# Routed experts: control by expert, all weight remainders on VectorE, and gathers in another order

**Trace summary.** One profiled execution on the slowest core, in us unless ns is written; L12 is line 12 of the kernel. 1 busy time (PEld: TensorE's weight loads), 2 busy tenths in 40 slices (PEclk: granted clock), 3 DMA queues, 4 the chain that ended last, 5 costly groups with the idle time before them and its releaser, 6 DMA issues. The chain is left out here.

```text
span 4223.6 us, 54057 instructions
## 1 busy us (share of the span) xinstructions
PE 4016.6 (95%) x17851; PEld 3242.7 (77%) x17852; DVE 2050.9 (49%) x2685; ACT 1917.2 (45%) x2451; POOL 1054.9 (25%) x989
## 2 busy tenths in 40 slices
PE   8999999999979999999999998999999999999997
PEld 6888888888768888888888886777777777777776
DVE  4222222222355555555555554555555565555654
ACT  3222222222167676766767665333334343434332
POOL 2010101010023000000000001544544555555553
PEclk9999999999999999999999998999999999999999
DMA  4121212121130100001000012655555555555552
GB/s 163 58 91 58 91 58 90 59 91 48 48 83 31 60 30 30 30 30 60 30 30 30 30 40 102 218 183 182 182 184 180 187 194 194 212 181 195 195 187 88
DMA packets 197685, 446.83 MB, mean 106 GB/s; under 512 B 19706, under 2 KB 36282, under 8 KB 193795
## 3 DMA queue, kind: packets, MB, share of 16 engines
q1 hardware_dynamic: 165170, 346.24, 22.9%
q0 software_dynamic: 32464, 99.94, 6.6%
HBM read 345.38 MB, written 104.68 MB: 107 GB/s over the span
## 5 line engine op out<-in xcount | busy, mean ns | idle before, releaser
L85 PE MATMUL gate<-xT,w_hi 128*128 128x512 f32 x1536 | 601.2, 391 | 2.6 <-DVE b2all L961 2.6
L87 PE MATMUL gate<-xT,w_lo 128*128 128x512 f32 x1536 | 600.5, 391 | 0.0
L86 PE MATMUL gate<-xT,w_hi 128*128 128x512 f32 x1536 | 598.2, 389 | 0.0
L1201 DVE TENSOR_TENSOR wlo<-raw,whi 128x2048 fp32r<-128x2048 f32 x128 | 488.1, 3813 | 23.1 <-ACT whi L1197 23.1
L1408 PE MATMUL tY<-whi,thT 128*128 128x512 f32 x1264 | 432.0, 412 | 31.0 <-DVE thT L1341 27.2
L521 DVE TENSOR_TENSOR h_act<-h_act,psU 128x512 f32<-128x512 f32 x128 | 88.0, 687 | 685.4 <-PE psU L87 685.3
L1197 ACT ACTIVATE whi<-raw 128x2048 fp32r<-128x2048 f32 x192 | 367.4, 1914 | 42.1 <-PE tU L87 22.7
L855 POOL COPY state<-hs 128x1 f32<-128x1 f32 x128 | 23.6, 184 | 1320.5 <-DVE hs L936 1320.5
L85 PEld LDWEIGHTS gate<-xT,w_hi 128*128 128x128 f32 x1536 | 289.0, 188 | 65.0 <-DVE b2all L961 4.2
L87 PEld LDWEIGHTS gate<-xT,w_lo 128*128 128x128 f32 x1536 | 288.8, 188 | 62.7
L86 PEld LDWEIGHTS gate<-xT,w_hi 128*128 128x128 f32 x1536 | 289.1, 188 | 62.1
(11 more groups left out here) (194 smaller groups left out, 8512.1 us busy)
## 6 DMA issues: line engine op xcount, KB each, us to landing
raw<-in_L_ffn_routed_gate_w SPq DMA_DIRECT2D x64, 1024.0 KB, 5.5
raw<-in_L_ffn_routed_up_w SPq DMA_DIRECT2D x64, 1024.0 KB, 5.1
raw<-in_L_ffn_routed_down_w SPq DMA_DIRECT2D x64, 1024.0 KB, 8.0
xT_dram<-xT SPq DMA_DIRECT2D x16, 2048.0 KB, 6.3
xT<-xT_dram SPq DMA_DIRECT2D x14, 2048.0 KB, 8.0
x_in<-in_L_attn_x SPq DMA_DIRECT2D x16, 1024.0 KB, 5.9
xs_dram<-x_in SPq DMA_DIRECT2D x16, 1024.0 KB, 4.4
ss_dram<-y_sb SPq DMA_DIRECT2D x64, 256.0 KB, 2.1
```

Of the source, the lines that this page charges most:

```text
L85: pe.matmul(out, w[0], x[0], start=start, stop=False)
L86: pe.matmul(out, w[0], x[1], start=False, stop=False)
L87: return pe.matmul(out, w[1], x[0], start=False, stop=stop)
L1201: eng.tensor_tensor(wlo[q][:], raw[q][:], whi[q][:], ALU.subtract).then_inc(wlo_done[q], 1)
```

**Old kernel.**

- time, median of 3 (lowest to highest): 4234.06 us (4233.11 to 4236.3)
- the profiled execution's own time: 4225.34 us
- its span: 4223.6 us
- mean granted TensorE clock: 0.986 of full speed
- busy: TensorE, VectorE, ScalarE, GpSimd: 95%, 49%, 45%, 25%
- routed sweep, TensorE's first use of a weight remainder: at 2620.6 us

**Reference program.**

```python
topk_ids = jnp.argmax(logits, axis=-1)            # one of 32 experts for a token
topk_val = jnp.max(logits, axis=-1)
xs = x * jax.nn.sigmoid(topk_val)[:, None]
order = jnp.argsort(topk_ids)
sorted_x = xs[order]
g = ragged_dot(sorted_x, routed_gate_w, tokens_per_expert)    # 512 -> 1024
u = ragged_dot(sorted_x, routed_up_w, tokens_per_expert)      # 512 -> 1024
d = ragged_dot(silu(g) * u, routed_down_w, tokens_per_expert) # 1024 -> 512
routed_out = d[argsort(order)]
# the whole: x + s * silu(shared_out + routed_out), s from the recurrence
```

**Patch.** Control: before, every tile reads its expert and whether the expert changes after it from two tables, which VectorE computes during the recurrence; after, a loop over the experts reads the first tile of this and of the next one, runs the tiles but the last without splits, and the last with them; the last expert has its own copy of the code. All six remainders are VectorE's, each with its place in the order of a tile, and the first expert's six stand ahead of the first tile. On GpSimd, ss and xr are gathered at the head of a tile, xg two tiles ahead, and the scatter stands at the tile's end and waits until the one before has landed. ScalarE forms the next x's high half before U1's. Semaphores that tested "from the second tile on" get one increment ahead.

```diff
-    BY_POOL = (U0, D0)
-        def tiles(eng, body, switches=True):
-            def one(t, e):
-                if not switches:
-                    return body(t, e, False)
-                s = eng.value_load(tile_switch[0:1, bass.ds(t, 1)], min_val=0, max_val=1)
-                with eng.If(s > 0):
-                    body(t, e, True)
-                with eng.Else():
-                    body(t, e, False)
...
+        def experts(eng, tile):
+            def expert(e, split):
+                t0 = eng.value_load(starts[0:1, bass.ds(e, 1)], min_val=0, max_val=NS - 1)
+                t1 = eng.value_load(starts[0:1, bass.ds(e + 1, 1)], min_val=1, max_val=NS)
+                with eng.If(t1 > t0 + 1):
+                    tile(t0, e, False)
+                    with eng.If(t1 > t0 + 2):
+                        tile(t0 + 1, e, False)
+                        with eng.If(t1 > t0 + 3):
+                            with eng.Fori(2, NT) as r:
+                                with eng.If(t1 > t0 + r + 1):
+                                    tile(t0 + r, e, False)
+                tile(t1 - 1, e, split)
+            with eng.Fori(0, E - 1) as e:
+                expert(e, True)
+            expert(E - 1, False)
...
 # GpSimd
+            def tile(t, e, split):
+                pool.tensor_copy(at_this[:], gather_at[:, bass.ds(t, 1)]).then_inc(at_this_done, 1)
+                pool.wait_ge(at_this_done, t + 1)
+                settle(pool, settled)
+                fetch(ss[:], ss_dram, at_this[:], ss_loaded)
+                fetch(xr[:], x_rows, at_this[:], xr_loaded)
+                pool.wait_ge(xg_loaded, (t + 2) * 16)
...
+                pool.wait_ge(turned_x, t + 2)
+                settle(pool, settled)
+                fetch(xg[:], xs_dram, at_next[:], xg_loaded)
                 pool.wait_ge(yo_done, t + 1)
                 settle(pool, settled)
+                pool.wait_ge(out_stored, (t + 1) * 16)
...
-                if switch:
-                    split_lo(pool, U0, e + 1)
-                    split_lo(pool, D0, e + 1)
...
 # ScalarE
                 hi(G1)
+                x_hi(t + 1)
                 hi(U1)
                 h_hi(1)
-                x_hi(t + 1)
                 hi(D0)
...
 # VectorE
-            lo(G0, 0)
+            split_lo(dve, G0, 0)
             x_lo(0)
-            lo(G1, 0)
+            for q in (U0, G1, U1, D0, D1):
+                split_lo(dve, q, 0)
...
+                lo(G0)
                 h_mul(0)
-                nxt(G0)
+                lo(U0)
                 h_lo(0)
                 h_mul(1)
-                nxt(G1)
+                lo(G1)
+                x_lo(t + 1)
                 h_lo(1)
-                x_lo(t + 1)
-                nxt(U1)
+                lo(U1)
...
                 dve.tensor_tensor(zb[:], psY[:], ss[:, 0:D], ALU.add).then_inc(z_done, 1)
+                lo(D0)
...
                 dve.tensor_tensor(yo[:], yo[:], xr[:], ALU.add).then_inc(yo_done, 1)
-                nxt(D1)
+                lo(D1)
```

More of the change, by code:

```diff
@@ L30 @@
 EPS = 1e-5
-GROUP = 8
 class Shapes:
@@ L49, in __init__ @@
         self.NS = self.NT + self.E
-        self.GROUPS = -(-(self.NS - 1) // GROUP)
-        self.PLACES = 1 + self.GROUPS * GROUP
 class Kit:
@@ L713, in recurrence_sweep @@
 def recurrence_sweep(nc, z, xT, xT_dram, W1, b1s, W2, b2, i0, ss_dram, slot, token, tok_dram, first_tile,
-                     tile_expert, tile_switch):
+                     starts):
     KD, NB, D, B, NCH = z.KD, z.NB, z.D, z.B, z.NCH
@@ L742, in recurrence_sweep @@
         state = k.sb("state", [P, NB])
[L743 to L746, removed]
         i1 = k.sb("init_sigmoid", [P, NB])
@@ L782, in recurrence_sweep @@
         b2_mm = k.sem("b2_mm")
-        places = k.sem("places")
+        starts_done = k.sem("starts_done")
         table_written = k.sem("table_written")
@@ L848, in _ @@
             pool.memset(tiny[:], TINY).then_inc(rows_set, 1)
-            pool.iota(iota_t[:], [[1, L]], base=0, channel_multiplier=0,
-                      allow_small_or_imprecise_dtypes=True).then_inc(places, 1)
             def tail(U, kb):
@@ L963, in _ @@
             lo(1)
[L965 to L985, removed]
+            dve.tensor_copy(starts[:], first_tile[0:1, :]).then_inc(starts_done, 1)
             def body(u0, seq, first):
@@ L1011, in body @@
                         output(seq * CPS + n // NB - 1)
-                    if first:
-                        for e in range(n * (E + 1) // UPS, (n + 1) * (E + 1) // UPS):
-                            count_starts(e)
             sequences(dve, body)
@@ L1019, in _ @@
             output(NCH - 1)
-            finish_places()
+            dve.wait_ge(starts_done, 1)
         @block.tensor
@@ L1076, in _, with routed_sweep @@
             outputs(B * UPS - 1, UPS - 1, NCH - 1)
-def routed_sweep(nc, z, x, rgw, ruw, rdw, xs_dram, ss_dram, tok_dram, tile_expert, tile_switch,
-                 ident, out):
-    KD, NI, D, E, NS, T = z.KD, z.NI, z.D, z.E, z.NS, z.T
+def routed_sweep(nc, z, x, rgw, ruw, rdw, xs_dram, ss_dram, tok_dram, starts, ident, out):
+    KD, NI, D, E, NS, NT, T = z.KD, z.NI, z.D, z.E, z.NS, z.NT, z.T
     HALF = z.I // 2
@@ L1111, in routed_sweep @@
         clipped = k.sb("clipped", [P, NS])
-        gather_at = k.sb("gather_at", [P, z.PLACES + 1], I32)
-        scatter_at = k.sb("scatter_at", [P, z.PLACES], I32)
+        gather_at = k.sb("gather_at", [P, NS + NT + 2], I32)
+        scatter_at = k.sb("scatter_at", [P, NS + NT + 2], I32)
         at_next = k.sb("at_next", [P, 1], I32)
@@ L1125, in routed_sweep @@
         wlo_done = [k.sem(f"wlo_done{q}") for q in range(PARTS)]
-        used = [k.sem(f"used{q}") for q in range(PARTS)]
         settled = k.sem("settled")
@@ L1131, in routed_sweep @@
         table = k.sem("table")
-        at_done = k.sem("at_done")
-        at_out_done = k.sem("at_out_done")
         xg_loaded = k.sem("xg_loaded")
+        xr_loaded = k.sem("xr_loaded")
         ss_loaded = k.sem("ss_loaded")
-        xr_loaded = k.sem("xr_loaded")
         out_stored = k.sem("out_stored")
@@ L1140, in routed_sweep @@
         xlo = k.sem("txlo")
+        at_next_done = k.sem("at_next_done")
+        at_this_done = k.sem("at_this_done")
+        at_out_done = k.sem("at_out_done")
+        zs_done = k.sem("zs_done")
+        yo_done = k.sem("yo_done")
+        hhi = [k.sem(f"thhi{n}") for n in range(2)]
+        used = [k.sem(f"used{q}") for q in range(PARTS)]
         sg_done = [k.sem(f"tsg_done{n}") for n in range(2)]
@@ L1143, in routed_sweep @@
         turned_h = [k.sem(f"turned_h{n}") for n in range(2)]
-        hhi = [k.sem(f"thhi{n}") for n in range(2)]
         hlo = [k.sem(f"thlo{n}") for n in range(2)]
         z_done = k.sem("z_done")
-        zs_done = k.sem("zs_done")
         zm_done = k.sem("zm_done")
-        yo_done = k.sem("yo_done")
         block = ctx.enter_context(nc.Block())
-        def tiles(eng, body, switches=True):
-            def one(t, e):
-                if not switches:
-                    return body(t, e, False)
-                s = eng.value_load(tile_switch[0:1, bass.ds(t, 1)], min_val=0, max_val=1)
-                with eng.If(s > 0):
-                    body(t, e, True)
-                with eng.Else():
-                    body(t, e, False)
[L1164 to L1172, removed]
+        def experts(eng, tile):
[14 more added lines that the diff above has]
+            expert(E - 1, False)
         def part(q, e):
@@ L1191, in _, with split_hi, split_lo @@
                     sp.dma_start(raw[q][:], part(q, e)).then_inc(raw_loaded[q], 16)
-        def split_hi(act, q, e, t):
+        def split_hi(act, q, e):
             act.wait_ge(raw_loaded[q], (e + 1) * 16)
-            if t is not None:
-                act.wait_ge(used[q], t + 1)
             act.activation(whi[q][:], raw[q][:], ACT.Copy).then_inc(whi_done[q], 1)
-        def split_lo(eng, q, e):
-            eng.wait_ge(whi_done[q], e + 1)
-            eng.tensor_tensor(wlo[q][:], raw[q][:], whi[q][:], ALU.subtract).then_inc(wlo_done[q], 1)
+        def split_lo(dve, q, e):
+            dve.wait_ge(whi_done[q], e + 1)
+            dve.tensor_tensor(wlo[q][:], raw[q][:], whi[q][:], ALU.subtract).then_inc(wlo_done[q], 1)
         @block.gpsimd
@@ L1207, in fetch @@
                                         in_offset=bass.IndirectOffsetOnAxis(ap=at, axis=0)).then_inc(done, 16)
-            def scatter(t):
+            pool.wait_ge(table, 4)
+            for t in range(2):
+                at_least(pool, xg_loaded, t * 16)
+                pool.tensor_copy(at_next[:], gather_at[:, t:t + 1]).then_inc(at_next_done, 1)
+                pool.wait_ge(at_next_done, t + 1)
+                at_least(pool, turned_x, t)
+                fetch(xg[:], xs_dram, at_next[:], xg_loaded)
[7 more added lines that the diff above has]
+                settle(pool, settled)
```

(129 more changed lines are left out.)

**Effect.** Faster: a run takes 3.7% less time than it did.

The changed kernel takes 4077.09 us (median; 4076.46 to 4077.65) against 4233.59 us: ratio 0.963, 95% interval 0.9614 to 0.9647. The profiled executions differ by less, 147.6 us in span (4223.6 to 4076.0): the profiled execution of before was itself 8 us under the median. What follows accounts for those 147.6 us.

A forecast was written before the change was run, and what follows sets the result against it. The prediction took TensorE to set the pace in the routed sweep, losing time to waits on VectorE. Its terms, -118 + 6 + 10 + 5 = -97 us, gave 4137 us, range 4100 to 4205.

The forecast's parts named there:

- the new control: Dispatch by expert, two register loads and up to three branches an expert, may show at some tile boundaries: 5 us allowed.
- The first term: TensorE's waits on h (72.9 us), its remainder (27.2) and issue behind them (18.1) go: -118 us.
- the third: In the very first tile the product waits once for all six remainders and their loads: about +10 us.
- A weight remainder ahead of h: First remainder ahead of product h on VectorE: some 0.2 us later per change of expert, 31 times, +6 us.
- The strongest way to the other side: Branches over larger code starve TensorE's queue 1.5 us per boundary; 79 tiles lose 119 us, about 4255 us; slower had 0.11.

**Why the prediction was wrong.**

The direction and the mechanism were right, the size was not: a gain of 97 us was forecast, with a range of 4100 to 4205 us, and 156.5 us came, to 4077.09 us. The forecast was a sum: 118 us of stalls that vanish, less 6 us for a remainder that now stands ahead of the product h, 10 us for the first tile and 5 us for the new control. The first term was mis-sized, the third was not there.

**The main cause.** GpSimd no longer forms weight remainders beside VectorE. With all six remainders put on VectorE in the kernel before, with the old control and gathers, it took 4065.4 us against 4232.88 us: 167.5 us gained. With two remainders put back on GpSimd the changed kernel took 4335.44 us, and with GpSimd only subtracting what nobody reads, on buffers of the same shape, 4296.02 us. While a GpSimd remainder of 4.6 us runs, a VectorE remainder stands still: it takes 2.28 us alone, 4.0 to 6.7 us beside one of GpSimd's in the kernel before, and up to 11.10 us beside two in a row. VectorE, which feeds TensorE the product h and its remainder, therefore came late at each of the 31 changes of expert. The Trainium skill ("SBUF — State Buffer", section "Who interferes with whom") has the rule: GpSimd's ports to SBUF, the on-chip memory of the operands, are VectorE's second pair, an exclusive lock, and a VectorE instruction with two SBUF inputs contends with a GpSimd instruction that reads SBUF. The traces agree: the 11.10 us are, within 0.2 us, 2.28 us plus the 8.94 us shared with GpSimd's two.

**The step that failed: the price of the stalls.** The prediction summed three wait rows of TensorE (72.9 us on h, 27.2 us on its remainder, 18.1 us on issue behind them), 118 us, and took that for the whole cost of the stalls. They cost 156 us: behind the first tile the tiles of before took 162.7 us more than 78 plain ones of 17.86 us, and 6.9 us of that stayed when the remainders alone were moved. The 44 us between the rows and the 162.7 us are of two kinds. First, TensorE's clock: behind 11 of the stops it was at 1.2 GHz for 44 us together, and the matmuls that follow these stops took some 19 us more than elsewhere. Second, some 25 us at the 94 waits of the three rows (31, 26 and 37), 0.27 us each: a wait row counts from the end of the last matmul, but matmuls overlap (0.39 us long, 0.23 us apart), and the overlap is lost at each stop. At one stop the row says 2.18 us, while from the last matmul's start (2937.47) to the next one's (2940.04) it is 2.57 us, 2.34 us more than the usual step. The restart is slower too: the transposes take 0.41 us in place of 0.35. After, no such wait is left behind the first tile. The half clock could be read before, in stretches such as 3100 to 3300 us with a mean clock of 0.97.

**The first tile, +10 us forecast**, because its first product h now waits for all six remainders. It took 31.9 us before and 31.9 us after. TensorE does wait there (8.3 us), but before had waits of its own there, on GpSimd's remainders (2.8 and 3.8 us), with VectorE's remainders held to 4.02 and 4.92 us. With the remainders alone moved, and only three of the first six ahead of the product, the first tile took 26.1 us: against that the changed kernel spends 5.8 us more, which the comparison with before hides.

**A weight remainder ahead of h (+6 us) and the new control (+5 us).** These 11 us were about right. After, the 78 tiles take 16.4 us more than plain ones; less the 6.9 us that were there without the stalls, 9.5 us are new. A tile with splits takes 18.32 us: 0.25 us on h, 0.06 us at the restart, and 0.17 us more from its last matmuls to the next tile; the tile behind it takes 0.1 us more. The strongest way to the other side was that larger code starves TensorE's queue at every tile, by 1.5 us. It did not come: after, TensorE has no wait on issue behind the first tile, and a plain tile takes 17.83 us.

**The rest of the change** gives nothing back. Against the kernel with the remainders alone moved, the changed one is 11.7 us slower by the medians and 14.2 us by the spans of the profiled executions: 5.8 us in the first tile, 9.5 us in the others (16.4 less 6.9), less 1.4 us by an earlier start, plus 0.3 us behind the last tile. TensorE waits for a gather in neither kernel behind the first. Which of order, control and gathers takes what of the 9.5 us was not tried one by one.

**The sum as it came out**: -146.2 us in tiles 2 to 79 (-155.7 for the stalls, +9.5 new), +0.1 in the first, -1.8 by the earlier start, +0.3 behind the last tile, which is the 147.6 us between the spans. The 156.5 us of the medians are 9 us more, nearly all because the profiled execution of before was 8 us under its median. Its mean clock was 0.986, that of seven other executions of before 0.983 to 0.985; where those lost the time is not shown.

**What to carry to other kernels.**

Work moved to GpSimd to relieve VectorE was no relief here, where the VectorE instruction had both operands in SBUF and GpSimd's read there too: compare one instruction's shortest and longest time in the trace (2.28 and 6.69 us here), and look at what the other engine did in the longest. Price a stall of TensorE by the distance between matmuls and the granted clock behind it, not by the wait row alone: 118 us of waits came with 156 us of time here.

**What the hardware showed beside that.**

GpSimd is held up in turn. Its timeline of the changed kernel, around a VectorE remainder from 2893.40 to 2895.68 and one from 2897.66 to 2899.95, and in the next tile without them:

```profile
2893.76 2.78 POOL L1168 DMA_INDIRECT shared_and_s<-ss_dram,at_this  x1 [0.83 <-POOL at_this L1180]
...
2897.80 2.18 POOL L1188 COPY at_next<-gather_at 128x1 int32 x1
...
2913.72 0.99 POOL L1168 DMA_INDIRECT shared_and_s<-ss_dram,at_this  x1 [0.83 <-POOL at_this L1180]
...
2915.97 0.19 POOL L1188 COPY at_next<-gather_at 128x1 int32 x1
```

A copy of one number per partition takes 2.18 us in place of 0.19, and the issue of a gather 2.78 in place of 0.99; TensorE waits for neither. Who begins first goes first: in the run with GpSimd's useless subtractions, which take 3.61 us where nothing holds them, one that begins 0.76 us into a VectorE remainder takes 4.97 us, and that remainder keeps its 2.28.

VectorE instructions with one input from PSUM, the memory that TensorE writes to, were not held: the sum zb, read from tY (in PSUM) and SBUF, took its 0.69 us in the middle of GpSimd's useless work, while the two behind it with both inputs in SBUF took 4.72 and 4.08 us.

And two GpSimd remainders back to back kept VectorE waiting through both (11.10 us). In the useless work GpSimd waits for the end of its first subtraction before the second, and there VectorE got its turn between them (4.72 us).
